# Second-layer expert weights: one fetch from memory for each tile in place of a resident copy

### Which function is being tuned?

```python
x = x + _L0_xattn_ref(ctx_1024, _layernorm(x), ...)
x = x + _L0_ffn_ref(_layernorm(x), gate_w, w1, b1, w2, b2, gamma, beta)
x = x + _L1_xattn_ref(_layernorm(x), ctx_1024, mask, ...)
x = x + _L1_ffn_ref(_layernorm(x), ...)

# _L0_ffn_ref: w1 is (8, 256, 1024), w2 is (8, 1024, 256)
probs = softmax(einsum('bld,de->ble', xn, gate_w)); w, idx = top_k(probs, 2)
w = w / sum(w); cw = sum(w[..., None] * one_hot(idx, 8), axis=2)
h = gelu(einsum('bld,edh->eblh', xn, w1) + b1)
out_e = einsum('eblh,ehd->ebld', h, w2) + b2
output = einsum('ble,ebld->bld', cw, out_e) + residual
```

### What was edited?

The resident copy, its eight loads in the routing stage and VectorE's copies are gone. The second-layer weights of each tile are fetched from memory by SyncE into one of two buffers, after the second layer of the tile two before has ended; TensorE waits for the landing.

```diff
-        @block.sync
-        def _(sp):
-            load_weights(sp)          # eight loads of 1 MB, in choose_slots
...
-        w1s, w2s = sb("w1s", [P, 2, DC * FF]), sb("w2s", [P, FC * D])
+        w1s, w2s = sb("w1s", [P, 2, DC * FF]), sb("w2s", [P, 2, FC * D])
...
+            def load_second(s, j):
+                e = sp.value_load(tile_expert[0:1, ds(s, 1)], min_val=0, max_val=E - 1)
+                sp.wait_ge(y_done, s - 1 + LEAD)
+                sp.dma_start(w2s[:, j, :].rearrange("p (f d) -> p f d", f=FC),
+                             a["L0_ffn_w2"][ds(e, 1), :, :].rearrange("e (f p) d -> p (e f) d", p=P)).then_inc(w2_loaded[j], 16)
...
             load_first(0, 0)
+            load_second(0, 0)
             load_first(1, 1)
+            load_second(1, 1)
             sp.dma_start(b1r[:], a["L0_ffn_b1"].rearrange("e (f p) -> (e f) p", p=P)).then_inc(b1_loaded, 16)
             for j in range(2):
                 load_first(2 + j, j)
                 load_b2(j, j)
+                load_second(2 + j, j)
             with sp.Fori(1, LAST // 2 - 1) as u:
                 for j in range(2):
                     load_first(u * 2 + 2 + j, j)
                     load_b2(u * 2 + j, j)
                     store(u * 2 - 2 + j, j)
+                    load_second(u * 2 + 2 + j, j)
             load_first(LAST, 0)
+            load_second(LAST, 0)
...
-            def second_layer(s, j):
-                pe.wait_ge(w2_put, s + 1 + LEAD)
+            def second_layer(s, u, j):
+                pe.wait_ge(w2_loaded[j], (u + 1) * 16 + LEAD)
                 pe.wait_ge(h_act, s * FC + FC + LEAD)
                 pe.wait_ge(y_biased, s - 1 + LEAD)
                 for f in range(FC):
-                    mm = nc.tensor.matmul(ps[:, YB + j, 0:D], hid_t[:, j, f, :], w2s[:, f * D:(f + 1) * D],
+                    mm = nc.tensor.matmul(ps[:, YB + j, 0:D], hid_t[:, j, f, :], w2s[:, j, f * D:(f + 1) * D],
                                           start=(f == 0), stop=(f == FC - 1))
...
-            def put_second(s):
-                e = dve.value_load(tile_expert[0:1, ds(s, 1)], min_val=0, max_val=E - 1)
-                dve.wait_ge(y_done, s + LEAD)
-                nc.vector.tensor_copy(w2s[:, :], w2[:, ds(e * (FC * D), FC * D)]).then_inc(w2_put, 1)
...
             with dve.Fori(0, LAST // 2 - 1) as u:
-                put_second(u * 2 + 1)
                 add_b2(u * 2, u, 0)
-                put_second(u * 2 + 2)
                 add_b2(u * 2 + 1, u, 1)
```

More of the change, by code:

```diff
@@ L687, in _, with route @@
             dve.wait_ge(ln_x, TILES)
-def route(nc, a, outer, logits, ps, load_weights):
+def route(nc, a, outer, logits, ps):
     results = nc.dram_tensor("slot_results", [SLOT_TILES * P, D], F32, kind="Internal").ap()
@@ L697, in route, with choose_slots @@
     token = keep("token", [P, SLOT_TILES], U32)
-    choose_slots(nc, logits, ps, slot, share, tile_expert, token, load_weights)
+    choose_slots(nc, logits, ps, slot, share, tile_expert, token)
     return results, slot, share, tile_expert, token
-def choose_slots(nc, logits, ps, slot, share, tile_expert, token, load_weights):
+def choose_slots(nc, logits, ps, slot, share, tile_expert, token):
     with ExitStack() as ctx:
@@ L861, in _, with expert_tiles @@
             step(V.tensor_copy(token[:], ps[:, 3, 0:SLOT_TILES]))
-def expert_tiles(nc, a, ident, ps, gamma, beta, rows_dram, rows_stored, results, tile_expert, token, weights):
-    w2, w_loaded = weights
+def expert_tiles(nc, a, ident, ps, gamma, beta, rows_dram, rows_stored, results, tile_expert, token):
     with ExitStack() as ctx:
@@ L878, in expert_tiles @@
         y = sb("y", [P, 2, D])
-        w1s, w2s = sb("w1s", [P, 2, DC * FF]), sb("w2s", [P, FC * D])
-        rows_loaded, w1_loaded, b2_loaded, stored = ([sem(f"{n}{j}") for j in range(2)]
-                                                     for n in ("rows_loaded", "w1_loaded", "b2_loaded", "stored"))
+        w1s, w2s = sb("w1s", [P, 2, DC * FF]), sb("w2s", [P, 2, FC * D])
+        rows_loaded, w1_loaded, w2_loaded, b2_loaded, stored = (
+            [sem(f"{n}{j}") for j in range(2)] for n in ("rows_loaded", "w1_loaded", "w2_loaded", "b2_loaded", "stored"))
         b1_loaded, b1_turned, b1_ready = sem("b1_loaded"), sem("b1_turned"), sem("b1_ready")
-        x_turned, x_evac, w2_put, h_done, h_act, y_done, y_biased = (sem(n) for n in (
-            "x_turned", "x_evac", "w2_put", "h_done", "h_act", "y_done", "y_biased"))
+        x_turned, x_evac, h_done, h_act, y_done, y_biased = (sem(n) for n in (
+            "x_turned", "x_evac", "h_done", "h_act", "y_done", "y_biased"))
         XB, HB, YB = 0, 2, 6
@@ L891, in _ @@
         def _(sp):
-            for s in w1_loaded + b2_loaded + stored:
+            for s in w1_loaded + w2_loaded + b2_loaded + stored:
                 sp.sem_inc(s, LEAD)
@@ L967, in second_layer, with step @@
                 for f in range(FC):
-                    mm = nc.tensor.matmul(ps[:, YB + j, 0:D], hid_t[:, j, f, :], w2s[:, f * D:(f + 1) * D],
+                    mm = nc.tensor.matmul(ps[:, YB + j, 0:D], hid_t[:, j, f, :], w2s[:, j, f * D:(f + 1) * D],
                                           start=(f == 0), stop=(f == FC - 1))
                 mm.then_inc(y_done, 1)
[L972 to L976, removed]
+            def step(s, u, j, nxt):
+                first_layer(*nxt[:3])
+                turn_rows(nxt[0] + 1, *nxt[3:])
+                second_layer(s, u, j)
             pe.wait_ge(b1_loaded, 16)
@@ L983, in _ @@
             with pe.Fori(0, LAST // 2 - 1) as u:
-                step(u * 2, 0, (u * 2 + 1, u, 1, u + 1, 0))
-                step(u * 2 + 1, 1, (u * 2 + 2, u + 1, 0, u + 1, 1))
-            step(LAST - 2, 0, (LAST - 1, LAST // 2 - 1, 1, LAST // 2, 0))
+                step(u * 2, u, 0, (u * 2 + 1, u, 1, u + 1, 0))
+                step(u * 2 + 1, u, 1, (u * 2 + 2, u + 1, 0, u + 1, 1))
+            step(LAST - 2, LAST // 2 - 1, 0, (LAST - 1, LAST // 2 - 1, 1, LAST // 2, 0))
             first_layer(LAST, LAST // 2, 0)
-            second_layer(LAST - 1, 1)
-            second_layer(LAST, 0)
+            second_layer(LAST - 1, LAST // 2 - 1, 1)
+            second_layer(LAST, LAST // 2, 0)
         @block.scalar
@@ L1029, in _ @@
         def _(dve):
-            for s in (w2_put, y_biased):
-                dve.sem_inc(s, LEAD)
-            def put_second(s):
-                e = dve.value_load(tile_expert[0:1, ds(s, 1)], min_val=0, max_val=E - 1)
-                dve.wait_ge(y_done, s + LEAD)
-                nc.vector.tensor_copy(w2s[:, :], w2[:, ds(e * (FC * D), FC * D)]).then_inc(w2_put, 1)
+            dve.sem_inc(y_biased, LEAD)
             def add_b2(s, u, j):
@@ L1042, in add_b2 @@
                 nc.vector.tensor_tensor(y[:, j, :], ps[:, YB + j, 0:D], b2r[:, j, :], ALU.add).then_inc(y_biased, 1)
-            dve.wait_ge(w_loaded, 16 * E)
-            put_second(0)
             with dve.Fori(0, LAST // 2 - 1) as u:
-                put_second(u * 2 + 1)
                 add_b2(u * 2, u, 0)
-                put_second(u * 2 + 2)
                 add_b2(u * 2 + 1, u, 1)
-            put_second(LAST - 1)
             add_b2(LAST - 2, LAST // 2 - 1, 0)
-            put_second(LAST)
             add_b2(LAST - 1, LAST // 2 - 1, 1)
@@ L1652, in build @@
             with ExitStack() as c2:
[L1653 to L1663, removed]
+                results, slot, share, tile_expert, token = route(nc, a, c1, logits, ps)
+                expert_tiles(nc, a, ident, ps, gamma, beta, rows_dram, rows_stored, results, tile_expert, token)
             tail(nc, a, x_sb, ctx_t, ident, ps, aff, (results, slot, share), out)
```

### What does the profiler show before the change?

How to read it: one execution, slowest core, us unless ns; L and a number is a source line. 1 busy time by engine, 2 the same in 40 slices (tenths; PEclk the granted TensorE clock), 3 DMA queues, 4 the chain that set the end, 5 groups by cost and what they waited for, 6 DMA issues and landing times. The chain is left out here.

```text
span 1695.8 us, 28185 instructions
## 1 busy us (share of the span) xinstructions
PE 1585.3 (93%) x9912; PEld 1115.2 (66%) x9912; DVE 919.3 (54%) x1729; ACT 803.6 (47%) x1685; POOL 483.6 (29%) x533
## 2 busy tenths in 40 slices
PE   6999999999999999999999999569999995679998
PEld 4566666666666666666666666369999994346566
DVE  5556556555556865555555566622222213687784
ACT  3555445554555554545544555114445542345354
POOL 2333333333333333333333333111111113445210
PEclk9999999999999999999999999769999998799999
DMA  2000000000000000000000000455555554100000
GB/s 88 1 1 13 14 1 14 14 1 14 13 1 13 13 2 13 21 18 14 1 13 14 1 4 1 134 194 191 201 204 204 199 195 125 39 25 22 17 13 25
DMA packets 60564, 88.68 MB, mean 52 GB/s; under 512 B 7004, under 2 KB 47688, under 8 KB 60456
## 3 DMA queue, kind: packets, MB, share of 16 engines
q1 hardware_dynamic: 57048, 77.93, 14.1%
q0 software_dynamic: 3408, 9.31, 1.6%
HBM read 77.92 MB, written 9.31 MB: 51 GB/s over the span
## 5 line engine op out<-in xcount | busy, mean ns | idle before, releaser
L602 DVE TENSOR_SCALAR_CACHE_REDUCE at_probs<-ps,at_ctx_nmx 128x1024 f32<-128x1024 f32 x256 | 318.6, 1282 | 291.5 <-PE ps L281 291.5
L487 ACT ACTIVATE at_pt<-ps 128x512 f32<-128x512 f32 x256 | 138.9, 595 | 487.9 <-PE ps L295 487.9
L255 POOL TENSOR_SCALAR at_probs<-at_probs,at_rden 128x1088 f32<-128x1088 f32 x256 | 297.0, 1173 | 170.9 <-DVE at_rden L610 170.9
L480 ACT ACTIVATE at_probs<-at_probs,at_nmx 128x1088 f32<-128x1088 f32 x256 | 306.3, 1201 | 8.4 <-DVE at_probs L602 8.0
L295 PEld LDWEIGHTS ps<-ident,at_probs 128*128 128x128 f32 x2048 | 227.1, 141 | 119.0 <-issue 65.1
L295 PE MATMUL ps<-ident,at_probs 128*128 128x128 f32 x2048 | 272.8, 276 | 2.4 <-ACT at_pt L487 2.4
L281 PE MATMUL ps<-at_k_nat,at_q_nat 64*128 64x512 f32 x1024 | 254.4, 615 | 6.8 <-issue 2.6
L316 PE MATMUL ps<-at_pt,at_v_tok 128*64 128x256 f32 x2048 | 249.3, 386 | 0.0
L316 PEld LDWEIGHTS ps<-at_pt,at_v_tok 128*64 128x64 f32 x2048 | 135.8, 136 | 94.6 <-issue 37.4
L250 POOL COPY at_probs<-at_s_ctx 128x128 f32<-128x128 f32 x128 | 37.0, 289 | 531.6 <-PE ps L301 389.8
L616 DVE COPY at_pt<-ps 128x512 f32<-128x512 f32 x256 | 164.6, 685 | 42.9 <-PE ps L295 42.8
(11 more groups left out here) (236 smaller groups left out, 1808.2 us busy)
## 6 DMA issues: line engine op xcount, KB each, us to landing
ex_w1s<-in_L_ffn_w SPq DMA_DIRECT2D x39, 1024.0 KB, 5.0
ex_w<-in_L_ffn_w SPq DMA_DIRECT2D x8, 1024.0 KB, 11.8
ex_b2r<-in_L_ffn_b SPq DMA_DIRECT2D x39, 128.0 KB, 4.4
slot_results<-ex_y SPq DMA_DIRECT2D x39, 128.0 KB, 4.2
at_w_pair<-in_L_xattn_Wkv SPq DMA_DIRECT2D x32, 128.0 KB, 2.4
x_sb<-in_x SPq DMA_DIRECT2D x4, 512.0 KB, 5.2
at_w_pair<-in_L_xattn_Wq SPq DMA_DIRECT2D x16, 128.0 KB, 2.3
at_wo<-in_L_xattn_Wo SPq DMA_DIRECT2D x16, 128.0 KB, 2.1
```

The source lines that it names most:

```text
L255: nc.gpsimd.tensor_scalar(cols, cols, rden[:, g % SLOTS, h:h + 1], 1.0, ALU.mult, ALU.mult).then_inc(normed, 1)
L480: nc.scalar.activation(cols, cols, ACT.Exp, bias=nmx[:, s, h:h + 1], scale=-1.0, accum_out=den[:, s, h:h + 1]).then_inc(exp_done, 1)
L487: nc.scalar.activation(pt[:, (m // 2) % 2, 0, 4 * i:4 * i + 4, (m % 2) * P:(m % 2) * P + P], ps[:, TB + i, :].rearrange("p (c q) -> p c q" ...
L602: nc.vector.tensor_scalar(probs[:, s, token_cols(h)], psf[:, 1024 * h:1024 * h + TOK], -1.0, ctx_nmx[:, t // 4, c:c + 1], ALU.mult, ALU.mi ...
```

### What were the times without the change?

| what | value |
|---|---|
| median of 3 runs (lowest to highest) | 1696.46 us (1696.23 to 1697.38) |
| the profiled execution: its time, its span | 1697.49 us, 1695.8 us |
| mean granted TensorE clock | 0.968 |
| busy share of the span: TensorE, its weight loads, VectorE, ScalarE, GpSimd | 93%, 66%, 54%, 47%, 29% |
| DMA | 88.68 MB, mean 52 GB/s |
| landing of one row gather in the expert stage, median | 5.0 us |

### Did it help?

Change in run time: +3.0%.

The changed kernel takes 1749.26 us (median of 4 runs, 1741.22 to 1750.43) against 1696.9 us; the ratio is 1.0297, with a 95% interval of 1.028 to 1.0313. The profiled execution took 1748.32 us, its span 1746.5 us.

The account below looks back on a forecast made before the run. It took TensorE as the expert stage's limit before, and fetch order with nearly full DMA as deciding after. 1696.5 + 25 (loop) + 6 (start) - 1 gave about 1727 us; it predicted 1730 us, range 1706 to 1770.

Parts of the forecast that it names:

- VectorE's copies and the resident loads give back almost nothing: Expert stage: removing VectorE's copy gives at most 1.4 us; leaving out the eight resident loads beside the routing gives nothing.
- The DMA engines would be nearly full, at 7.1 us of transfers in a tile of 7.2 us, but would fit: Expert-stage tile: 3.0 and 2.7 us of weight loads plus some 1.4 us of other transfers, 7.1 in 7.2 us.
- The order of issue decides: Expert loop: first-layer fetch of s+3 goes behind second-layer fetch of s+2, taking about 8.5 us instead of 5.0.
- A tile of 7.85 us, 25 us in the loop: Expert loop: two tiles take 8.5 + 7.2 us, so 39 x 0.65 = 25 us more.
- The bias 6 us later at the start: Start of the expert stage: first-layer bias lands behind four weight loads instead of two, 6 us later.
- A lower clock in TensorE's gaps: Expert stage: possible extra beyond the 1727 us sum, alongside a less efficient full queue; likeliest case put at 1730 us.
- The strongest way to end not slower: Expert stage: fetches land just inside 7.2 us, row gathering mostly hides the 6 us start delay; 1696 us; same 0.05, faster 0.04.

### Why was the prediction right in its mechanism and short in one term?

The kernel takes 1749.26 us instead of 1696.9 us. The main cause is the order of two fetches in SyncE's program. In each tile the first-layer weights that TensorE needs next go out only when the second layer has ended, and behind 1 MB of second-layer weights, so a tile takes 8.35 us instead of 7.18. With the first-layer fetch put ahead, and the same bytes, the kernel took 1701.09 us against 1697.22. The rest is the start, where the first-layer bias stood behind four weight fetches of 1 MB instead of two. With the bias put ahead of the second-layer weights too, the kernel took 1694.98 us.

- **VectorE's copies and the resident loads give back almost nothing: right.** Second-layer matmuls had waited 1.4 us for the copy in the whole stage. With both orders put right, and no copies, the time was 0.9993 of before (0.9982 to 1.0003).
- **The DMA engines would be nearly full, at 7.1 us of transfers in a tile of 7.2 us, but would fit: right.** With the first-layer fetch put ahead they show a share of 0.99 to 1.01 at 341 to 348 GB/s in windows of 40 us, and TensorE still has no gap. In the changed kernel the share is about 0.88: it is lower because of the waiting, and not the cause of it. The Trainium skill ("DMA: Bandwidth & Descriptors", Specifications) puts the HBM limit of one core at about 358 GB/s, from 716 GB/s of a stack divided by two cores; the 341 to 348 GB/s lie just below it. It is no ceiling here, though: before the change, the first weight fetches of the expert stage ran at 389 GB/s from 1124 to 1128 us.
- **The order of issue decides, as two tiles take the way of the first-layer fetch and then 7.2 us of matmuls: right.** After the end of a second layer both fetches go out, and the first-layer weights land 9.2 us later. With only one eighth of the second-layer weights ahead and the same waits, they landed 4.9 us after their issue instead of 7.5, and the kernel took 1706.48 us. The Trainium skill ("DMA: Bandwidth & Descriptors", "Two DMAs through the same engine are not ordered") says that within one queue of an engine descriptors start in order, but not that they finish so; here the twelve pairs between 1204 and 1300 us also landed in order. By the medians of the stage the second-layer weights land 5.9 us after the end of the layer and the first-layer weights 3.3 us after them.
- **A tile of 7.85 us, 25 us in the loop: the step that failed, in size.** The prediction took 8.5 us for the fetch (5.0 for a fetch alone, 3.0 for the weights ahead, 0.5 for contention) and 7.2 us for what follows. In the middle of the stage about 9.5 us were measured (0.2 until the first issue, 1.5 between the issues, 7.6 to the landing, 0.2 until TensorE goes on), and 7.5 us of matmuls behind the wait, which no longer overlap those before it. Together that is 17.0 us for two tiles, 8.5 us for one, where 8.47 were measured. The largest miss is the second-layer fetch that goes first: its weights were in after 5.9 us, where the sum had the 5.0 us of a first-layer fetch; why it took longer was not tested. The loop cost 43.9 us instead of 25.
- **The bias 6 us later at the start: right, 7.1 us in the trace**, and 6.1 us when this order was put right on top of the loop's.
- **A lower clock in TensorE's gaps, as a reason for a longer time: it came once and was small.** Behind the gap from 1159.16 to 1161.61 us the granted clock was 0.50 from 1162 to 1165 us, and the first layer took 5.43 us instead of 3.73, 1.7 us more. In the 40 us windows from 1180 to 1380 us, with 35 to 36.5 us of work in each, the clock stays at 1.00. The prediction allowed 3 us above its sum for this and for a less efficient queue; of the 19 us by which the sum for the loop fell short, the clock explains these 1.7 us and the longer way of the fetch most of the rest.
- **The strongest way to end not slower, fetches that land inside 7.2 us after all and a start that is hidden by row gathering: neither happened.** The landing took 7.5 us from an issue that already came 1.7 us late, and the first matmul came 7.1 us later. With the same bytes, only the other order brought it about in these runs.

### What carries over to other kernels?

When a new fetch shares an issuing queue with one that feeds the critical engine, work out where each stands in program order and what the queue waits for between them; the fetch that is needed first should go out first, also when the other buffer has come free. Here a DMA share of 0.88 beside waits for DMAs went with a limit of latency and order, and another order brought it to 1.00 with the same bytes; so it is worth trying the order before cutting bytes. Small loads that gate a start, such as a bias, go ahead of large ones that are needed later.

### What did the runs show of the hardware?

At a DMA share of 1.00 (339 to 348 GB/s in 40 us windows) a first-layer fetch of 1 MB landed after 6.5 to 6.7 us (medians) instead of 5.0 us at a share of about 0.6, a second-layer fetch of 1 MB after 7.1 us, and row gathers after 5.9 to 6.1 us instead of 5.0; TensorE's matmuls kept their 379 ns and 277 ns. So full DMA engines beside a busy TensorE did not slow it here.

TensorE's granted clock stayed at 1.00 (2.4 GHz) in the five 40 us windows from 1180 to 1380 us of the changed kernel, with gaps of up to 2.1 us that make up a tenth of that time. It fell once in its loop: after TensorE had been idle for 2.45 us it was 0.50 (1.2 GHz) from 1162 to 1165 us, then 1.00 again. With only the bias put ahead at the start, the same happened behind a gap of 2.83 us, where the first layer took 5.46 us.
